# A graph-network layer on one core: two message buffers with the radial layers between the pair sums, the shift packed into the destination word, the self part kept in the record table's space

## Chip, cores and metric

One core of one Trainium2 chip runs the whole program. The metric is the device time of one execution in microseconds (us). The engines are TensorE (PE, with its weight loads as PEld), VectorE (DVE), ScalarE (ACT), GpSimd (POOL) and SyncE (SP), which only issues DMAs here.

## What is computed

The layer is a message-passing step on 6,250 nodes of 128 features (32 scalars and 32 vectors of 3) and 200,000 edges sorted by destination. Cut to what matters:

```python
h = relu(layernorm(x))
rbf = cut(d) * sin(k*pi*d/6) / (k*pi*d/6)          # 8 functions of the edge's length d, zero for d > 6
weight = silu(silu(rbf @ fc_w1) @ fc_w2) @ fc_w3   # 8 -> 64 -> 64 -> 4 x 32, scaled
l1_s, l1_v = linear(h)                             # per node, 32 scalars and 32 x 3
gs, gv = l1_s[src], l1_v[src]                      # gathered for each edge
msg_s = [w00*gs*sh0, w11*dot(gv, sh1)/sqrt(3)]
msg_v = [w01*gs*sh1, w10*gv*sh0]
agg = segment_sum(msg, dst) / clip(count(dst), 1)
out = x + sc(h) + tanh(agg_s @ alpha_w) * linear2(agg)
```

With the given data about one edge in eight has a length of at most 6; the others give a zero message and count only in the mean. The kernel therefore makes lists of the edges that matter.

## The kernel before

**Two lists.** The edges are cut into two parts: part 0 of 125 rows x 776 edges and part 1 of 125 rows x 824 edges. `list_rows(q)` on DVE marks in each row the listed edges (within the cutoff, or last of a destination's run without one) and works out by how many places each listed edge has to move so that the list has no holes (`shift`). The move is done in `STEPS` passes: pass k moves by 2^k every element whose bit k of `shift` is set. For part 0 only edge numbers are moved (in 16 bits), and POOL later fetches the 32-byte records from `rec_tab` by indirect DMA (`first_records`, 96 of them in 12 groups of 8). For part 1 the payload itself moves: `pay4` (4 words, the harmonics) and `pay3` (3 words: distance, source packed with the run's count, destination + 1), each by one copy_predicated for each of the ten passes (lines 822 and 823) under the mask `took`. Lines 818 (bit), 819 (move), 821 (took, written to PSUM) and 824 (new shift) are the bookkeeping of a pass. After the passes lines 828, 833 and 835 zero what lies behind the row's end, and `place_b` (line 1230, PE) puts the seven words of each row at their place in the list by matmuls with a one-hot; `placed_out` (lines 854 to 865, DVE) turns the result into records, and SP writes them to `rec_list`.

**Work between the passes.** `between(k)` puts other DVE work behind pass k: `norm` (the layer norm's scale of some batches of nodes, lines 749 and 750), `add_self` (line 758: the part `sc(h)` is added to `base`), and the first steps of groups 0 and 1 of the loop. Beside the passes PE and ACT work through 13 batches of nodes: transposition, centring, squares, and `lin1` (line 1266), whose result ACT scales and copies into `lss` (line 595) and sends to `l1_tab`. `lss` has two slots, so batch B waits until `add_self` has taken batch B-2.

**The loop.** The list is worked off in groups of 1,024 edges (`G` = 8 tiles of 128); with this data there are 25. `edge_loop` runs turns of two groups; `half(i, s)` is group g = 2i + s, with s the buffer. Turn counts come from a register, by loops of 64, 32, 16, 8, 4, 2 and 1 turns behind branches: here 8 + 2 + 1 turns and three halves behind them. In a half the engines have this order (each engine runs its own program in order and waits on semaphores):

- DVE: `messages(g)` (lines 975 to 994, ten operations; they need the gathered rows, the layers' result `ps_w` and ACT's `gsh0`), `windows(g+1)` (956 to 963; needs PE's `first_dst`), `one_hot_of(g+1)` (998), four loads of window starts into registers, `add_sum` 0 (1003, adds 128x432 of PSUM to the aggregate), `spans`, `radial(g+2)` (924 to 936; writes the gather's indices `src_g`), `add_sum` 1, `basis(g+2)` (941 to 950; needs ACT's sines), `add_sum` 2 and 3.
- PE: `first_dst(g+1)` (1318), four pair sums (1328 and 1331: ten matmuls each; sum q needs `add_sum` q-2), `outside(g+1)` (1323) behind the first, then the whole `radial_mlp(g+2)`: transposition (1298), first layer (1301), second (1304), third (1310), with an ACT operation between each two.
- ACT: `times_first(g+1)` (636, eight operations; waits for the gathered rows), `sines(g+2)` (650, 652), copy of the transposition (656), `hot_copy(g+1)` (666), and the two Silu of the layers (660, 662).
- POOL: `sources(g+2)`, eight indirect DMAs of 128 rows each (472), once `src_g` is written and `messages(g)` is done.
- SP: the load of the records of group g+4 once `radial(g+2)` is done.

There is one `msg`, one `hot16` and one `cnt16` buffer. `messages(g+1)` can't start before the last pair sum of g has been read, which `add_sum` 3 of g, ahead of it on DVE, ensures.

**Before and behind the loop.** The aggregate lies in `big`, whose space holds the record table and the list work first, so ACT zeroes it in two pieces (627 ahead of the loop's layers, 671 after line 835). Behind the loop PE projects the aggregate (1403), DVE adds (1183), SP writes the output.

## Time and profile before

| What | us |
|---|---|
| median of 3 runs (lowest, highest) | 660.74 (655.75, 662.18) |
| the profiled execution, its own time | 658.81 |
| span of its trace, first to last instruction | 657.1 |
| DVE busy | 474.3 (72%) |
| PE busy | 417.3 (64%) |
| POOL busy | 320.0 (49%) |
| ACT busy | 210.9 (32%) |
| mean granted TensorE clock (1 = 2.4 GHz) | 0.815 |

The span is 1.7 us shorter than the execution's own time; the sum of the prediction is made in the span's time and the 1.7 us are added. A busy share is a mean over stages; in the windows by stage one sees which engine is full in which. In a timeline the number in brackets is how long the engine stood idle ahead of the row, and who released it; "issue" there means that nothing shown by the profile was waited for (branches, loads of registers).

### The profile page before, as it was taken

Reading aid. Unit: us, or ns where it says so; the run is one execution under the profiler, and the core shown is the slowest. Engines: PE = TensorE matmul, PEld = TensorE weight load, DVE = VectorE, ACT = ScalarE, POOL = GpSimd, SP = SyncE. Lnnn points to the kernel's source line nnn. Section 1 sums busy time; section 2 is a strip of 40 time slices with the busy share of each in tenths; the row PEclk is TensorE's granted clock in tenths of the full one; section 3 lists DMA queues with packets and bytes.
Section 4 is the critical chain, followed back from the end, with each engine's and each line's share of the span. In section 5 each row is a group of like instructions: output and inputs, shape, how many; then the busy total and the mean of one; then the engine's idle time right before and its main releaser. Section 6 shows DMA issues by size and latency. Waiting matters only on the chain.

```text
span 657.1 us, 8525 instructions
## 1 busy us (share of the span) xinstructions
PE 417.3 (64%) x2183; PEld 329.4 (50%) x2183; DVE 474.3 (72%) x1095; ACT 210.9 (32%) x478; POOL 320.0 (49%) x336
## 2 busy tenths in 40 slices
PE   0523858570058927778677677777758677776495
PEld 0312645450036926556566555655547565554495
DVE  7988799999995147776777766667666786776345
ACT  3411434435114123333333333333333333333000
POOL 4006777777748006464645645465544454644000
PEclk9956576865556959797988897989797997979688
DMA  9970212221110011111111111111111111111024
GB/s 202 365 172 3 43 36 42 40 54 37 25 28 10 5 37 41 30 46 30 45 31 35 44 30 42 26 42 30 38 38 36 36 36 32 40 32 32 2 60 139
DMA packets 38936, 34.38 MB, mean 52 GB/s; under 512 B 15517, under 2 KB 34563, under 8 KB 38513
## 3 DMA queue, kind: packets, MB, share of 16 engines
q0 software_dynamic: 9472, 13.52, 9.2%
q1 hardware_dynamic: 22396, 13.96, 8.9%
q10 hardware_dynamic: 7020, 6.35, 3.0%
q8 instruction: 20, 0.33, 0.2%
q14 instruction: 28, 0.23, 0.1%
HBM read 23.32 MB, written 10.43 MB: 51 GB/s over the span
## 4 chain that ended last, share of the span: by engine, by line
DVE 31%; PE 26%; issue 16%; POOL 10%; ACT 7%; DMA 5%; DVEq 4%; POOLq 0%; ACTq 0%
POOL hT L472 9%; PE ps L1310 7%; DMA hT<-l_tab,src_g 5%; DVE work L823 5%; PE ps L1328 4%; PE ps L1304 4%; ACT work L636 3%; PE ps L1403 3%; DVEq L1125 3%; PE ps L1230 3%; PE ps L1301 2%; DVE work L822 2%; DVE big L819 2%; DVE big L824 2%; DVE ps L821 2%
## 5 line engine op out<-in xcount | busy, mean ns | idle before, releaser
L472 POOL DMA_INDIRECT hT<-l_tab,src_g x200 | 206.9, 1035 | 206.9 <-DVE src_g L926 151.3
L1328 PE MATMUL ps<-work 128*128 128x144 f32 x800 | 131.9, 311 | 53.0 <-DVE big L1003 25.2
L1328 PEld LDWEIGHTS ps<-work 128*128 128x128 f32 x800 | 111.8, 203 | 62.3 <-DVE big L1003 33.6
L477 POOL DMA_INDIRECT rec_st<-rec_tab,ids x96 | 105.5, 1099 | 72.8 <-DVE ids L876 43.8
L636 ACT ACTIVATE work<-hT,recw 128x128 f32<-128x128 f32 x200 | 61.1, 388 | 143.7 <-DMA hT<-l_tab,src_g 122.0
L1003 DVE TENSOR_TENSOR big<-big,ps 128x432 f32 x100 | 60.5, 605 | 49.5 <-PE ps L1331 37.3
L1310 PE MATMUL ps<-w,work 128*128 128x256 f32 x200 | 71.8, 522 | 17.2 <-ACT work L662 17.2
L1310 PEld LDWEIGHTS ps<-w,work 128*128 128x128 f32 x200 | 49.7, 261 | 54.2 <-ACT work L662 45.5
L1266 PE MATMUL ps<-wl,hT 128*128 128x256 f32 x98 | 36.6, 519 | 32.9 <-ACT lss L595 32.9
L1304 PE MATMUL ps<-work,w 128*128 128x512 f32 x50 | 37.4, 839 | 17.2 <-ACT work L660 17.2
L822 DVE COPY_PREDICATED work<-ps,work 125x4092 f32<-125x4092 int32 (+9 forms) x10 | 43.0, 4302 | 0.3
L1266 PEld LDWEIGHTS ps<-wl,hT 128*128 128x128 f32 x98 | 21.6, 250 | 42.6 <-ACT lss L595 40.6
L975 DVE TENSOR_TENSOR work<-hT,recw 128x768 f32<-128x768 f32 x25 | 24.0, 958 | 26.0 <-issue 25.1
L595 ACT ACTIVATE lss<-ps,a_norm 128x256 f32<-128x256 f32 x49 | 22.2, 476 | 48.3 <-DVE base L758 23.7
L1301 PE MATMUL ps<-rbfT,w 64*128 64x128 f32 x200 | 31.9, 305 | 9.0 <-ACT rbfT L656 9.0
L1298 PE MATMUL ps<-ident,rbf 128*64 128x128 f32 x25 | 7.0, 282 | 43.3 <-DVE rbf L950 43.3
L1301 PEld LDWEIGHTS ps<-rbfT,w 64*128 64x128 f32 x200 | 26.6, 204 | 14.4 <-ACT rbfT L656 14.4
L998 DVE TENSOR_TENSOR work<-iota,dloc 128x1152 f32<-128x1152 f32 x25 | 33.8, 1351 | 0.0
L823 DVE COPY_PREDICATED work<-ps,work 125x3069 f32<-125x3069 int32 (+9 forms) x10 | 32.4, 3244 | 0.0
L1331 PE MATMUL ps<-work,cnt 128*128 128x144 bf16 x200 | 29.7, 231 | 0.0
L666 ACT ACTIVATE work<-work 128x1152 bf16<-128x1152 f32 x25 | 28.8, 1151 | 0.9 <-DVEq L1152 0.9
L662 ACT ACTIVATE work<-ps 128x512 f32<-128x512 f32 x25 | 14.9, 597 | 39.6 <-PE ps L1304 39.6
(194 smaller groups left out, 669.3 us busy)
## 6 DMA issues: line engine op xcount, KB each, us to landing
hT<-l_tab,src_g POOLq DMA_INDIRECT x200, 2.6
base<-in_x SPq DMA_DIRECT2D x4, 768.0 KB, 13.5
l_tab<-lss ACTq DMA_DIRECT2D x12, 256.0 KB, 2.3
rec_tab<-big ACTq DMA_DIRECT2D x1, 2716.0 KB
out_x<-base SPq DMA_DIRECT2D x6, 448.0 KB
rec_st<-rec_tab,ids POOLq DMA_INDIRECT x96, 2.4
work<-in_edge_attr SPq DMA_DIRECT2D x1, 1442.0 KB
big<-in_edge_attr SPq DMA_DIRECT2D x1, 1358.0 KB
```

What stands on the lines that cost most here:

```text
L472: po.indirect_dma_start(gath[:, s, t, :], None, l1_tab, bass.IndirectOffsetOnAxis(src_g[:, s, t:t + 1], 0)).then_inc(s_gat[s], 16)
L477: po.indirect_dma_start(rec_st[:, g, REC * t:REC * t + REC], None, rec_tab, bass.IndirectOffsetOnAxis(ids[:, G * g + t:G * g + t + 1], 0)) ...
L636: ins = nc.scalar.activation(gsh0[:, t, :], gath[:, s, t, :], ACT.Copy, scale=recw[:, s, t, SH:SH + 1])
L822: did(v.copy_predicated(pay4[:, 0:w - far, :], took[:, 0:w - far].unsqueeze(2).broadcast_to([ROWS, w - far, W4]), pay4[:, far:w, :]))
L823: did(v.copy_predicated(pay3[:, :, 0:w - far], took[:, 0:w - far].unsqueeze(1).broadcast_to([ROWS, W3, w - far]), pay3[:, :, far:w]))
L998: return v.tensor_tensor(hot[:, s, :, :], iota[:, :].unsqueeze(1).broadcast_to([P, G, WIN]), dloc[:, s, :].unsqueeze(2).broadcast_to([P, G ...
L1003: return v.tensor_tensor(part, part, ps_s[q % 2], ALU.add)
L1266: mm(ps_ls[b % 2], node, wl[:, :], start=True, stop=True).then_inc(s_lp, 1)
L1301: last = mm(ps_z[:, P * j:P * (j + 1)], w1[:, j, :], rbfT[:, :], start=True, stop=True)
L1304: mm(ps_z, w2[:, :], h1[:, :], start=True, stop=True).then_inc(s_z2, 1)
L1310: last = mm(ps_w[s][:, 2 * j:2 * j + 2, :], h2[:, P * j:P * (j + 1)], w3[:, :, :], start=True, stop=True)
L1328: mm(ps_s[q % 2][:, c, :], msg[:, 2 * q + t, P * c:P * (c + 1)], hot[:, s, 2 * q + t, :], start=(t == 0), stop=(t == 1))
```

## The change

**List of part 1.** The remaining shift is packed above the destination in the third word of `pay3` (`dst_shift`, as an integer: shift times 2^13 plus destination + 1), so it moves with the payload. A pass is then one operation that takes bit 13 + k of that word into `took`, and the two copies; lines 818, 819, 821 and 824 of before are gone for part 1 (part 0 keeps its own). Behind the passes a mask `kept` is made once, and the seven words are zeroed behind the row's end one by one, each with its own count of `s_pay`; `place_b` waits for the word that it needs. `placed_out` is divided: ACT reads the three pieces out of PSUM (`placed_read`), DVE unpacks.

**Self part.** `lin1`'s two halves are written by one ACT operation into `big`: the half for `l1_tab` into a ring of two slots, the self half into `self_part`, both in the space of the record table (so ACT waits for the table's DMA first). The `add_self` operations between the passes are gone; two big ones (128x3072 and 128x3200) stand behind the list. ACT's zeroing of `big` is in five pieces and later.

**First groups.** The steps of groups 0 and 1 sit behind earlier passes (4, 6, 7, 8 in place of 5, 8, 9), and `messages(0)` runs ahead of the loop.

**The loop.** `msg`, `hot16` and `cnt16` have two buffers; `gsh0` takes the space of `xT` and `sq`, `dot1` and `dot2` are one. In a half `messages(g+1)` now stands between `add_sum` 1 and 2 of g, `radial(g+2)` at the head; on PE the layers of g+2 stand between and behind the pair sums; on ACT `times_first(g+1)` stands behind `sines(g+2)`. The first 11 turns are one loop without a branch around it (`FIXED`), and the number of groups of part 1 is at least 12.

The core of the diff:

```diff
+MIN_B = 12
+FIXED = (LEAD + MIN_B - 2) // 2
+assert 2 * (FIXED + sum(TURNS)) + 3 >= GROUPS and LEAD >= 4 and MIN_B <= TB // G
...
+
+        def lin1_to(b):
+            start = b % (2 * XB) * C
+            step = SELF + b * C - start
+            return big[:, start:start + 2 * step].rearrange("p (k n) -> p k n", k=2)[:, :, 0:C]
 
...
-        dot1, dot2 = carve(G, MUL), carve(G, MUL)
-        msg = carve(G, 2 * C)
...
+        msg0 = sb("msg0", [P, G, 2 * C])
+        msg = [msg0[:, :, :], carve(G, 2 * C)]
+        hot16 = [hot16_0, carve(G * WIN // 2).bitcast(BF16).rearrange("p (t n) -> p t n", t=G)]
...
+            with engine.Fori(0, fixed) as k:
+                turn(k)
...
+            engine.reg_mov(done, fixed)
...
-            with engine.If(loops_n >= MANY):
+            with engine.If(loops_n > fixed):
                 for length in TURNS:
-                    if length >= MANY:
-                        some(length)
+                    some(length)
             engine.sem_inc(step, 1)
-            for length in TURNS:
...
                     act.wait_ge(s_lp, b + 1)
-                    nc.scalar.activation(lss[:, B % 2, b % XB, :], ps_ls[b % 2], ACT.Copy, scale=a_norm[:, b:b + 1]).then_inc(s_lsb, 1)
+                    nc.scalar.activation(lin1_to(b), ps_ls[b % 2].rearrange("p (k c) -> p k c", k=2), ACT.Copy, scale=a_norm[:, b:b + 1]).then_inc(s_lsb, 1)
                 act.wait_ge(s_lsb, last)
-                act.dma_start(l1_v[:, first:last, :], lss[:, B % 2, 0:last - first, 0:C]).then_inc(s_ltab[B % 2], 16)
+                act.dma_start(l1_v[:, first:last, :], l1_ring[:, B % 2, 0:last - first, :]).then_inc(s_ltab[B % 2], 16)
 
             def lin_weights():
...
-            act.wait_ge(s_rtab, 48)
-            nc.scalar.memzero(big[:, 0:TABLE_END]).then_inc(s_zero, 1)
-            late_weights()
 
...
-            act.wait_ge(s_pay, 2)
-            nc.scalar.memzero(big[:, TABLE_END:FC * AGGW]).then_inc(s_zero, 1)
+            late_weights()
+            act.wait_ge(s_lists, 1)
+            nc.scalar.memzero(big[:, SELF_END:place_at]).then_inc(s_zero, 1)
+            nc.scalar.memzero(big[:, place_end:FC * AGGW]).then_inc(s_zero, 1)
...
-            act.wait_ge(s_placed, 1)
             times_first(0, 0, 0)
...
+            act.wait_ge(s_pay, 1)
+            nc.scalar.memzero(big[:, place_at:place_end]).then_inc(s_zero, 1)
+            for k in range(2):
+                act.wait_ge(s_ltab[k], 16 * ((NXB + 1 - k) // 2))
+            for k in range(2):
+                act.wait_ge(s_base, k + 1)
+                nc.scalar.memzero(big[:, 0:SELF_HALF] if k == 0 else big[:, SELF_HALF:SELF_END]).then_inc(s_zero, 1)
...
+                act.wait_ge(s_plp, 2 * c + 1)
+                nc.scalar.activation(rec_b[:, :, SH:SH + W4], ps_b4.rearrange("p f t -> p t f"), ACT.Copy).then_inc(s_plr, 1)
+                act.wait_ge(s_plp, 2 * c + 2)
+                nc.scalar.activation(packed[:, :, :], ps_b3[:, 1:3, :], ACT.Copy).then_inc(s_plr, 1)
+                nc.scalar.activation(rec_b[:, :, 0], ps_b3[:, 0, :], ACT.Copy).then_inc(s_plr, 1)
+                act.wait_ge(s_plr, PLR * c + PLR)
...
+                if ahead:
+                    sines(g + 2)
...
                 if following:
                     times_first(g + 1, 1 - s, i + s)
                 if ahead:
-                    sines(g + 2)
-                    first_layer_in(g + 2)
+                    first_layer(g + 2)
+                if following:
                     hot_copy(g + 1, 1 - s)
...
+                if ahead:
+                    second_layer(g + 2)
...
+                    v.scalar_tensor_tensor(out=dst_shift[:, PAD:PAD + n], in0=shift[:, PAD:PAD + n], scalar=float(2 ** 13), in1=pay3[:, 2, PAD:PAD + n],
+                                           op0=ALU.mult, op1=ALU.add).then_inc(s_lists, 1)
+                    dve.wait_ge(s_lists, 1)
...
-                    link(v.tensor_scalar(bit[:, far:w], shift[:, far:w], k, 1, ALU.logical_shift_right, ALU.bitwise_and))
-                    link(v.tensor_tensor(move[:, far:w], bit[:, far:w], shift[:, far:w], ALU.mult))
                     if q == 1:
-                        link(v.tensor_tensor(took[:, 0:w - far], move[:, far:w], shift[:, 0:w - far], ALU.is_ge))
+                        link(v.tensor_scalar(took[:, 0:w - far], dst_shift[:, far:w], 13 + k, 1, ALU.logical_shift_right, ALU.bitwise_and))
                         did(v.copy_predicated(pay4[:, 0:w - far, :], took[:, 0:w - far].unsqueeze(2).broadcast_to([ROWS, w - far, W4]), pay4[:, far:w, :]))
-                        did(v.copy_predicated(pay3[:, :, 0:w - far], took[:, 0:w - far].unsqueeze(1).broadcast_to([ROWS, W3, w - far]), pay3[:, :, far:w]))
-                    link(v.tensor_tensor(shift[:, 0:w - far], shift[:, 0:w - far], move[:, far:w], ALU.max))
-                    if q == 1:
...
-                    v.scalar_tensor_tensor(out=pay4[:, :, :], in0=bit[:, 0:w].unsqueeze(2).broadcast_to([ROWS, w, W4]), scalar=0.0, in1=pay4[:, :, :],
-                                           op0=ALU.is_gt, op1=ALU.mult).then_inc(s_pay, 1)
-                    v.scalar_tensor_tensor(out=pay3[:, :, :], in0=bit[:, 0:w].unsqueeze(1).broadcast_to([ROWS, W3, w]), scalar=0.0, in1=pay3[:, :, :],
-                                           op0=ALU.is_gt, op1=ALU.mult).then_inc(s_pay, 1)
+                    link(v.scalar_tensor_tensor(out=kept, in0=place[:, 0:w], scalar=end_place[:, 0:1], in1=dst_shift, op0=ALU.is_lt, op1=ALU.mult))
+                    for f in range(W4):
+                        v.scalar_tensor_tensor(out=pay4[:, :, f], in0=kept, scalar=float(2 ** 13) - 0.5, in1=pay4[:, :, f],
+                                               op0=ALU.is_gt, op1=ALU.mult).then_inc(s_pay, 1)
+                    for f in range(W3):
+                        v.scalar_tensor_tensor(out=pay3[:, f, :], in0=kept, scalar=float(2 ** 13) - 0.5, in1=pay3[:, f, :] if f < 2 else kept,
+                                               op0=ALU.is_gt, op1=ALU.mult).then_inc(s_pay, 1)
...
+                v.tensor_single_scalar(unpacked[:, 0:2, :], packed[:, :, :], 2 ** 13 - 1, ALU.bitwise_and).then_inc(s_unp, 1)
+                v.tensor_single_scalar(unpacked[:, 2, :], packed[:, 0, :], 13, ALU.logical_shift_right).then_inc(s_unp, 1)
+                dve.wait_ge(s_unp, UNP * c + 2)
+                v.tensor_scalar(last_dst[:, :], unpacked[:, 1, :], 0.0, after_last[:, 0:1], ALU.is_equal, ALU.mult).then_inc(s_unp, 1)
+                v.tensor_copy(rec_b[:, :, SRC], unpacked[:, 0, :]).then_inc(s_unp, 1)
+                v.tensor_copy(rec_b[:, :, CNT], unpacked[:, 2, :]).then_inc(s_unp, 1)
...
-                if k == 5:
+                if k == 4:
                     radial(0, 0, 0, own)
-                if k == 8:
+                if k == 6:
                     basis(0, 0, own, first=True)
-                    hot_tiles_b(0)
                     radial(1, 1, 0, own)
-                if k == 9:
                     windows(0, 0)
+                if k == 7:
                     one_hot_of(0, 0)
                     spans(0, 0)
+                    hot_tiles_b(0)
+                if k == 8:
                     basis(1, 1, own)
...
+            dve.wait_ge(s_lsb, NBLK)
+            for lo, hi in ((0, NBLK // 2), (NBLK // 2, NBLK)):
+                v.tensor_tensor(base[:, lo:hi, :], base[:, lo:hi, :], self_part[:, lo:hi, :], ALU.add).then_inc(s_base, 1)
+            messages(0, 0, 0, own)
...
-                messages(g, s, i, own)
+                if ahead:
+                    radial(g + 2, s, i + 1, own)
                 if following:
                     windows(g + 1, 1 - s)
+                start = [dve.value_load(win0_i[0:1, s, q:q + 1], min_val=0, max_val=N - 1) for q in range(NPAIR)]
+                add_sum(g, s, 0, start[0])
+                if ahead:
+                    basis(g + 2, s, own)
+                if following:
                     one_hot_of(g + 1, 1 - s)
-                start = [dve.value_load(win0_i[0:1, s, q:q + 1], min_val=0, max_val=N - 1) for q in range(NPAIR)]
-
-                add_sum(g, s, 0, start[0])
+                add_sum(g, s, 1, start[1])
                 if following:
                     spans(g + 1, 1 - s)
-                if ahead:
-                    radial(g + 2, s, i + 1, own)
-                add_sum(g, s, 1, start[1])
-                if ahead:
-                    basis(g + 2, s, own)
+                    messages(g + 1, 1 - s, i + s, own)
                 add_sum(g, s, 2, start[2])
                 add_sum(g, s, 3, start[3])
...
+                sum_of(1)
+                if following:
+                    outside(g + 1)
+                if ahead:
+                    rbf_in(g + 2)
+                sum_of(2)
+                if ahead:
+                    first_layer(g + 2)
+                sum_of(3)
+                if ahead:
+                    second_layer(g + 2)
+                    first_dst(g + 2, s)
+                    third_layer(g + 2, s)
                 with pe.If(span > 0):
                     far_windows(s)
                 pe.sem_inc(s_pe, 1)
-                if ahead:
-                    radial_mlp(g + 2, s, False)
```

What stands where, as the built programs have it. First VectorE in the first pass of part 1's list and behind it; `big` holds the 16-bit rows, `work` the payload and, in the changed kernel, `dst_shift`; `ps` is the mask `took`. Before:

```order
L818 TENSOR_SCALAR big<-big 125x1023
L819 TENSOR_TENSOR big<-big 125x1023
L821 TENSOR_TENSOR ps<-big 125x1023
L822 COPY_PREDICATED work<-ps,work 125x4092
L823 COPY_PREDICATED work<-ps,work 125x3x1023
L824 TENSOR_TENSOR big<-big 125x1023
L749 RECIPROCAL rstd<-std 128x4
L750 TENSOR_TENSOR a_norm<-a_in,rstd 128x4
L758 TENSOR_TENSOR base<-base,lss 128x512 x2
```

VectorE in the changed kernel, from the packing operation on:

```order
L846 SCALAR_TENSOR_TENSOR work<-big,work 125x824
L853 TENSOR_SCALAR ps<-work 125x1023
L854 COPY_PREDICATED work<-ps,work 125x4092
L855 COPY_PREDICATED work<-ps,work 125x3x1023
L788 RECIPROCAL rstd<-std 128x4
L789 TENSOR_TENSOR a_norm<-a_in,rstd 128x4
```

Three of the six operations of a pass and the additions of the self part have gone, and one operation ahead of all passes has come.

TensorE in the loop: the layers of group g+2 (`rbf`, `rbfT`, `h1` and `h2` in `work`), then the next half with its pair sums (128x144). Before:

```order
L1298 MATMUL ps<-ident,rbf 64x128
L1301 MATMUL ps<-rbfT,w 128x128 x4
L1304 MATMUL ps<-work,w 128x512
L1310 MATMUL ps<-w,work 128x256 x4
L1317 REGISTER_ALU
L1318 MATMUL ps<-recw,first_row 128x4
L1366 ISA
L1368 TENSOR_LOAD span_i
L1368 ISA x2
L1371 ISA
L1328 MATMUL ps<-work 128x144 x4
L1331 MATMUL ps<-work,cnt 128x144 x2
```

TensorE in the changed kernel, from the transposition behind the second pair sum on:

```order
L1329 MATMUL ps<-ident,rbf 64x128
L1414 REGISTER_ALU
L1370 MATMUL ps<-work,msg 128x144 x4
L1373 MATMUL ps<-work,cnt 128x144 x2
L1334 MATMUL ps<-rbfT,w 128x128 x4
L1414 REGISTER_ALU
L1370 MATMUL ps<-work,msg 128x144 x4
L1373 MATMUL ps<-work,cnt 128x144 x2
L1339 MATMUL ps<-work,w 128x512
L1359 REGISTER_ALU
L1360 MATMUL ps<-recw,first_row 128x4
L1346 MATMUL ps<-w,work 128x256 x4
```

The third and fourth pair sum now stand between the transposition, the first and the second layer, and `first_dst` ahead of the third layer.

ScalarE in a half of the loop: the eight scalings of gathered rows (`hT` is the gather's buffer), sines, copy of the transposition, copy of the one-hot, two Silu. Before:

```order
L636 ACTIVATE work<-hT,recw 128x128 x8
L650 ACTIVATE sinv<-frac 128x64
L652 ACTIVATE cosv<-dc,half_pi 128x8
L656 ACTIVATE rbfT<-ps 64x128
L666 ACTIVATE work<-work 128x1152
L660 ACTIVATE work<-ps 128x512
L662 ACTIVATE work<-ps 128x512
```

ScalarE in the changed kernel:

```order
L662 ACTIVATE sinv<-frac 128x64
L664 ACTIVATE cosv<-dc,half_pi 128x8
L668 ACTIVATE rbfT<-ps 64x128
L643 ISA
L647 ACTIVATE xT_sq<-hT,recw 128x128 x8
L672 ACTIVATE work<-ps 128x512
L680 ACTIVATE work<-work 128x1152
L676 ACTIVATE work<-ps 128x512
```

The scalings, which wait for the gather, no longer stand ahead of the sines and the transposition's copy.

## Rows read from the trace of the kernel before

**Rows 1.** Windows by stage; columns: window, its length, busy us (instructions), clock, DMA share, GB/s.

```profile
75.30:194.30 119.00, 59.17 (x216) 41.18 (x216) 116.48 (x115) 47.33 (x93) 86.60 (x85) 0.66 0.19 38
...
208.30:230.20 21.90, 20.33 (x113) 20.14 (x111) 2.23 (x9) 8.50 (x2) 4.72 (x5) 0.99 0.04 5
...
236.30:620.60 384.30, 275.97 (x1531) 217.35 (x1531) 266.23 (x770) 127.08 (x331) 190.88 (x184) 0.87 0.14 34
620.60:657.10 36.50, 24.83 (x200) 24.27 (x200) 17.28 (x80) 1.68 (x8) 0.00 (x0) 0.89 0.33 91
```

**Rows 2.** Who waited for whom, 245 to 600 us: total, times, longest.

```profile
DVE big L1003 <- PE ps L1331: 27.2, 31, 2.0
DVE win_i L956 <- PE ps L1318: 24.6, 13, 3.7
...
DVE cut L941 <- ACT cosv L652: 15.6, 9, 2.5
...
ACT work L636 <- DMA hT<-l_tab,src_g: 115.0, 22, 8.0
```

**Rows 3.** Timeline of VectorE in the loop: start, length, what, idle before.

```profile
421.76 0.96 DVE L975 TENSOR_TENSOR work<-hT,recw 128x768 f32<-128x768 f32 x1 [0.83 <-issue]
...
436.73 0.96 DVE L975 TENSOR_TENSOR work<-hT,recw 128x768 f32<-128x768 f32 x1 [0.36 <-issue]
...
502.59 0.96 DVE L975 TENSOR_TENSOR work<-hT,recw 128x768 f32<-128x768 f32 x1 [0.69 <-issue]
...
507.33 0.20 DVE L994 SCALAR_TENSOR_TENSOR cnt<-recw,cnt 128x8 bf16<-128x8 f32 x1
...
508.97 0.16 DVE L956 CAST win_i<-ps 128x4 int32<-128x4 f32 x1 [1.44 <-PE ps L1318]
...
512.23 0.60 DVE L1003 TENSOR_TENSOR big<-big,ps 128x432 f32 x1 [1.35 <-PE ps L1331]
...
516.26 0.60 DVE L1003 TENSOR_TENSOR big<-big,ps 128x432 f32 x1 [0.30 <-PE ps L1331]
...
518.03 0.96 DVE L975 TENSOR_TENSOR work<-hT,recw 128x768 f32<-128x768 f32 x1 [1.16 <-issue]
```

**Rows 4.** Groups of VectorE's instructions, 75 to 207.5 us: count, busy us, mean ns, idle.

```profile
L821 DVE TENSOR_TENSOR ps<-big 125x1023 int32<-125x1023 int16 (+9 forms) x10 | 11.3, 1132 | 0.3
L758 DVE TENSOR_TENSOR base<-base,lss 128x512 f32<-128x512 f32 (+1 forms) x13 | 8.1, 663 | 0.2
L819 DVE TENSOR_TENSOR big<-big 125x1023 int16<-125x1023 int16 (+9 forms) x10 | 6.6, 657 | 0.3
L824 DVE TENSOR_TENSOR big<-big 125x1023 int16<-125x1023 int16 (+9 forms) x10 | 6.2, 622 | 0.0
...
L818 DVE TENSOR_SCALAR big<-big 125x1023 int16<-125x1023 int16 (+9 forms) x10 | 4.4, 435 | 0.1
```

**Rows 5.** Timeline of all engines from the last pass to the loop.

```profile
188.28 0.29 DVE L818 TENSOR_SCALAR big<-big 125x512 int16<-125x512 int16 x1
...
194.32 0.16 DVE L956 CAST win_i<-ps 128x4 int32<-128x4 f32 x1
...
198.06 0.23 DVE L950 TENSOR_TENSOR rbf<-sinv,rcut 128x64 f32<-128x64 f32 x1
...
208.27 20.36 PE L1230 MATMUL ps<-work 125*128 125x128 f32 x112
...
236.33 0.96 DVE L975 TENSOR_TENSOR work<-hT,recw 128x768 f32<-128x768 f32 x1 [6.12 <-issue]
```

**Rows 6.** TensorE's third layer in two neighbouring halves, and the clock there.

```profile
408.98 3.78 PE L1310 MATMUL ps<-w,work 128*128 128x256 f32 x8 [0.69 <-ACT work L662]
...
424.23 1.99 PE L1310 MATMUL ps<-w,work 128*128 128x256 f32 x8 [0.69 <-ACT work L662]
...
408.00:410.00 2.00, 1.31 (x4) 0.50 0.25 66
424.00:426.00 2.00, 1.77 (x8) 1.00 0.25 64
```

192 lines of the change are left out of this document (97 added, 95 removed).

## The prediction, made blind

> **What bounds the kernel now.** I read the windows by stage first, then the waits inside the loop, then the timelines of one half of the loop and of the way into it. The windows [rows 1] cut the span of 657.1 us: the passes over part 1's list take 119.0 us with DVE at 116.5 busy, so DVE alone bounds them. Then PE places the list, 21.9 us with DVE at 2.2: PE bounds that, and DVE is free. The loop takes 384.3 us for 25 groups, 15.4 a group, and there nobody is full: DVE is busy 266.2 us, that is 10.6 a group, PE 276.0, POOL 190.9. The stage behind it, 36.5 us, isn't touched by the change.
>
> Who waits in the loop [rows 2]: DVE for the pair sums (27.2 us), for the matmul behind `windows` (24.6), for ACT's sines (15.6); ACT for the gathered rows, 115.0 us in 22 waits. The last is the root. ACT's program has the scalings of gathered rows ahead of the sines; while it waits for the gather, the sines, the copy of the transposition and so the three layers of g+2 wait, PE has them all ahead of its next pair sums, and DVE stands. Part of what is printed as a wait for PE is DVE's own: 1.35 us ahead of the first `add_sum` of each half is the four loads of window starts.
>
> What DVE needs when nobody makes it wait comes from one half [rows 3]: from 502.59 to 518.03, 15.44 us. Of these 1.44 and 0.30 are waits, 13.70 remain. That half ends with 1.16 of issue; in the long loop it is 0.83 and 0.36 in turn, 0.60 on average. So DVE needs 13.70 - 1.16 + 0.60 = 13.1 us a group, 2.3 less than it gets now. Within this the ten operations of `messages` take from 502.59 to 507.53, 4.9 us.
>
> **The passes.** Removed for part 1: lines 818, 819, 821 and 824, in ten passes 4.4 + 6.6 + 11.3 + 6.2 = 28.5 us [rows 4]. Added: one operation a pass which reads a 32-bit word and writes the mask to PSUM. The trace has no such one. Nearest by operation is line 818 (one source, 16 bits, 435 ns on average, 4.4 in all), nearest by size and by destination line 821 (1,132 ns, 11.3 in all). I take line 821, since width and destination are its; ends 4.4 and 12.5. The copies stay as they are; the second is now waited for by itself, about 0.05 each, 0.5 in all. Together -28.5 + 11.3 + 0.5 = -16.7.
>
> The row for 16 bits against the row for PSUM is the whole question of this price. The Trainium skill (VectorE: DVE Perf Modes, "Why PSUM operands drop a tier") says that any operand in PSUM keeps a 32-bit operation at one element a cycle. By that the upper end is right and the term is -16.7; without it the mask would come at half the price and the term would be near -22.
>
> `add_self` leaves the passes: 13 operations, 8.1 us busy [rows 4], 7.8 with their overlaps. The same 6,272 columns are added in two pieces while PE places the list; DVE is free there for nearly 20 us [rows 1], `messages(0)` (4.9) fits in too, so they cost nothing; without that cover they would cost the 8 and the 5. The packing operation adds 1.2 and a wait of 0.1 in the plan.
>
> **From the passes to the placing.** Today the second group's layers start when `basis(1)` ends at 198.29 [rows 5], behind all passes, and PE begins to place at 208.27, 10.0 later; DVE's masks are ready by then. Now `basis(1)` stands ahead of the last pass, which takes 194.32 - 188.28 = 6.0 us, 4.7 after the saving in it. A `first_dst` of about 0.6 is new in PE's queue. So PE begins at 208.3 - 16.7 - 7.8 + 1.3 - 4.7 + 0.6 = 181.0. DVE must have the first word by then: `basis(1)` ends at 170.4, then the last pass 4.7, `kept` and the first word about 2.5: 177.6. The other words come every 1.2 us, faster than PE takes them (20.4 us for seven). Placing ends at 201.4.
>
> Then ACT reads PSUM (about 0.7) and DVE unpacks (1.3, and 0.2 between them); today DVE does both between 228.6 and 230.2 [rows 1, 5]. That gives 203.6. ACT is new in this path, and behind the layers it has all 19,272 columns of `big` to zero. In 208.3 to 230.2 it was busy 8.5 us, nearly all with 9,960 of them [rows 1], so 16 to 17 us, plus scalings and a copy, from about 179: about 200. That is a tie; I take nothing, with up to 3 us late in the range. The table's DMA, for which ACT now waits ahead of its first `lin1` copy, was issued long before; nothing.
>
> Into the loop DVE today needs 6.12 us of issue [rows 5], a row of skipped branches and jumps. There are fewer now; I take 4.5, ends 2 and 6.1. The loop begins at 208.1 in place of 236.3: **-28.2**.
>
> **The loop.** On DVE the same operations remain. What changes is who has to wait. At the head of half g DVE does `radial(g+2)` and `windows(g+1)`; the `first_dst` which the latter needs now ran in the half before. The pair sums 0 and 1 have been computed meanwhile, because `messages(g)` was done half a half earlier, in the other buffer. `basis(g+2)` comes one `add_sum` after the sines were made possible, and the sines no longer stand behind a wait for the gather. `one_hot` covers PE's sum 2 and `messages(g+1)` covers sum 3, the three layers and ACT's steps between them. So no wait of DVE has to remain.
>
> Is another engine late then? PE: 276.0 us over 25 groups at a mean clock of 0.87 [rows 1] are 11.0 a group, 9.6 at full clock. In its chain stay one hand-over to ACT of 0.69 [rows 6] ahead of the third layer and about 1.5 of other gaps (my estimate): 11.8, below 13.1. POOL: 190.9/23 = 8.3 busy and 8 x 0.3 between its issues, 10.7. The gather of g+2 starts with half g, and is needed by ACT a whole half and some 5 us later, 18 us; 10.7 and about 3.5 to land are 14. POOL, queued behind `messages(g)`, is not held: that was done half a half before `src_g`. ACT is busy 5.1. SP loads records two halves ahead. So DVE is the bound; I take 13.6 a group, 0.5 above its own sum for hand-overs that don't match.
>
> 23 full halves: 312.8. The next has no `radial` and `basis`, about 11.5; the last has only its four sums, about 6; leaving the loop once costs about 4 of jumps. Together 334.3 against 384.3: **-50.0**.
>
> **The sum.** 657.1 - 28.2 - 50.0 = 578.9 us of span, and 1.7 around it: 580.6, predicted as 581. That is the profiled execution's time (658.81) less 12%; the median of the runs shown, 660.74, lies 1.9 above that execution, inside their scatter.
>
> **Rival 1: the clock takes the gain back.** The third layer took 3.78 us in one half and 1.99 in the next, where the granted clock was 0.50 and 1.00, 1.2 and 2.4 GHz [rows 6]. At a mean clock c PE needs 9.6/c + 2.2: 13.1 are reached at c = 0.88, and at 0.73 the loop is back at today's 15.4. Then 23 x 1.8 = 41 us more: 622. For it: the layers are cut in pieces between the sums, each with a short stop for ACT or DVE, and today's mean is 0.87. Against it: most of today's low stretches follow the waits for the gather, which go, and PE's share rises from 11.0 of 15.4 to 9.6 of 13.6 at full clock.
>
> The Trainium skill (TensorE: Matmul & The Clock Gate, "A second HAM failure mode: psum-queue depth-cycling") tells of a kernel whose matmul engine, pausing shortly and often between groups of matmuls, went to and fro between the levels. By that rule interleaving would hurt and the time be this rival's 622; the trace so far shows the low level behind the longer stops.
>
> **Rival 2: the nodes' chain bounds the passes.** `norm` between passes 1 to 4 takes two batches each, and a pass is now some 9.6 us. The chain of ACT and PE was held by `add_self` and is free now, but at the clock of 0.66 in that stage [rows 1] two batches may need more than a pass. 59.2 us of PE and 47.3 of ACT in 119 bound it: if the chain ran serially DVE would lose up to some 20, I price it at 12: 593.
>
> **Rival 3: slower than before.** TensorE stays mostly at 1.2 GHz in the whole loop because no stretch of sums is long any more. Place: PE's chain in each half, all of it now between DVE's sums. 9.6/0.6 + 2.2 = 18.2 a group, 23 x 4.6 = 106 more: 687. It decides from 17.1 a group (where the 80 us are eaten up), a mean clock of 0.64. The trace never shows a whole half like that, so it's small.
>
> **Rival 4: the loop doesn't move.** A wait that I haven't seen ties `messages(g+1)` to something late, the gather for instance, and the loop stays at 15.4 at any clock: 622 too.
>
> **How the numbers follow.** Forecast 0.67 (own range 565 to 600), rival 1 0.13, rival 2 0.10, rival 4 0.07, rival 3 0.03. The range goes down to 563 (13.1 a group saves 11.5, a cheaper mask 6) and up to 614, a group of 15.0. A measurement of this kernel tells about 1% from no change. Faster by over 1%: all but rival 3 and an accident, 0.95; within 1%: 0.02; slower: 0.03.
>
> **What would show it.** In the changed profile: the mask operation near 1.1 us; no `add_self` between passes; placing begun near 181 and the loop near 208; in the loop DVE with hardly a wait for PE or ACT, a distance of 13.6 between neighbouring `messages`, ACT's wait for the gather without anyone behind it, PE's clock above 0.87. Wrong would be: DVE idle ahead of `add_sum` 0 (PE late: rival 1, with the clock's row beside it), ahead of `norm` (rival 2), or ahead of the first operation of `messages` (rival 4).

## The result and the profile after

The changed kernel takes 603.33 us (median of 4 runs, 600.93 to 605.09), the kernel before 660.0 beside it (655.75 to 662.18): ratio 0.9146, 95% interval 0.9086 to 0.9207. That is faster, and inside the range, but the gain is 57 us where the forecast had 79. The profiled execution has a span of 603.0 us where the sum gave 578.9: 24 us are missing. Of the kernel with the spread loads, further down, one run of four (584.82 us) was a slow one and is left out of its median.

Windows by stage of the changed kernel (window, length, busy us and instructions of PE, PEld, DVE, ACT and POOL, clock, DMA share, GB/s), to be held against [rows 1]:

```profile
77.40:174.90 97.50, 58.26 (x227) 41.06 (x227) 95.37 (x83) 37.62 (x88) 73.81 (x78) 0.74 0.21 43
174.90:204.00 29.10, 25.65 (x126) 23.90 (x126) 25.53 (x27) 22.64 (x21) 26.06 (x10) 0.89 0.09 20
204.00:567.00 363.00, 286.67 (x1530) 240.64 (x1528) 257.43 (x760) 124.71 (x331) 199.88 (x192) 0.81 0.15 38
567.00:603.00 36.00, 24.82 (x200) 24.27 (x200) 17.35 (x81) 1.67 (x8) 0.00 (x0) 0.88 0.33 92
```

The loop begins at 204.0 (forecast 208.1, before 236.3), so the way to it gained 32.4 and not 28.2. The loop takes 363 us (forecast 334.3, before 384.3): it gained 21, not 50. So all that is missing, 28.8 us, is missing in the loop, and 4 us of it came back ahead of it.

VectorE's groups of the changed kernel, 75 to 205 us (busy, mean ns, idle), beside [rows 4]:

```profile
L853 DVE TENSOR_SCALAR ps<-work 125x1023 int32<-125x1023 int32 (+9 forms) x10 | 11.2, 1118 | 0.2
L869 DVE SCALAR_TENSOR_TENSOR work<-work 125x1024 f32<-125x1024 f32 x4 | 8.0, 2090 | 0.0
L872 DVE SCALAR_TENSOR_TENSOR work<-work 125x1024 f32<-125x1024 f32 x3 | 3.5, 1264 | 0.0
```

The new mask (line 853) costs 11.2 us, forecast 11.3. The groups of lines 818, 819, 821, 824 and `add_self` are gone.

Timeline of the way into the loop (start, length, what, idle before), beside [rows 5]; first PE's rows, then ACT's, then DVE's:

```profile
176.43 3.78 PE L1346 MATMUL ps<-w,work 128*128 128x256 f32 x8 [0.69 <-ACT work L676]
180.29 20.52 PE L1261 MATMUL ps<-work 125*128 125x128 f32 x112
...
197.28 0.58 ACT L704 ACTIVATE rec_b<-ps 128x512 f32<-128x512 f32 x1
...
201.55 0.29 DVE L889 TENSOR_SCALAR unpacked<-packed 128x256 int32<-128x256 int32 x1 [2.44 <-ACT rec_b L707]
...
203.97 0.20 DVE L955 COPY recw<-rec 128x64 f32<-128x64 f32 x1 [0.93 <-DVE rec_b L896]
```

PE places from 180.29 (forecast 181.0) to 200.81. ACT was through with its zeroing at 197.3, so that tie cost nothing. DVE unpacks to 203.05. Then it enters the loop after 0.93 us, where 4.5 stood in the sum and 6.12 in the kernel before.

Waits inside the loop of the changed kernel, 204 to 567 us (total, times, longest), beside [rows 2]:

```profile
DVE big L1034 <- PE ps L1373: 44.0, 18, 4.5
DVE big L1034 <- issue: 32.0, 12, 3.3
DVE recw L955 <- issue: 17.7, 22, 3.7
...
ACT xT_sq L647 <- DMA hT<-l_tab,src_g: 0.9, 1, 0.9
```

ACT's wait for the gather fell from 115.0 us to 0.9: the mechanism of the change works. But DVE still stands ahead of the adding of sums, 76 us in 30 waits. By the first row that is TensorE's doing (the sign named for rival 1), by the second nobody's. The timelines decide how these rows are to be read, VectorE first, TensorE below it:

```profile
254.69 0.60 DVE L1034 TENSOR_TENSOR big<-big,ps 128x432 f32 x1 [4.49 <-PE ps L1373]
...
413.58 0.20 DVE L955 COPY recw<-rec 128x64 f32<-128x64 f32 x1 [0.89 <-issue]
...
415.18 0.17 DVE L994 SCALAR_TENSOR_TENSOR excess<-dloc,beyond 128x8 f32<-128x8 f32 x1
417.96 0.60 DVE L1034 TENSOR_TENSOR big<-big,ps 128x432 f32 x1 [2.60 <-issue]
...
419.22 1.35 DVE L1029 TENSOR_TENSOR work<-iota,dloc 128x1152 f32<-128x1152 f32 x1
...
427.83 0.20 DVE L955 COPY recw<-rec 128x64 f32<-128x64 f32 x1 [0.41 <-issue]
...
432.25 0.60 DVE L1034 TENSOR_TENSOR big<-big,ps 128x432 f32 x1 [2.64 <-PE ps L1373]
...
249.64 3.71 PE L1346 MATMUL ps<-w,work 128*128 128x256 f32 x8 [0.47 <-ACT work L676]
...
412.37 1.24 PE L1370 MATMUL ps<-work,msg 128*128 128x144 f32 x8
413.44 0.29 PE L1373 MATMUL ps<-work,cnt 128*128 128x144 bf16 x2
...
431.38 0.29 PE L1373 MATMUL ps<-work,cnt 128*128 128x144 bf16 x2
```

In the half that begins at 413.58, sum 0 was finished at 413.7, yet `add_sum` 0 started at 417.96, 2.6 us after `windows` had ended. Between the two stand the four loads of window starts, which run on DVE's own sequencer. Their rows, one set for 100 loads (min/median/max in ns):

```profile
L1156 DVEq TENSOR_LOAD <-win_i x100: 296/304/626, 205.6 to 561.8; - x100
L1156 DVEq FUSED_REGOPS  x100: 183/183/196, 205.9 to 562.1; - x100
L1156 DVEq SEQ_ASSERT  x100: 23/23/29, 206.2 to 562.4; - x100
```

Three steps, 0.51 us together, 0.65 with what lies between them; four loads are 2.6. In the kernel before `one_hot` (1.35 us) stood ahead of them, and 1.35 was left in view [rows 3]; now `windows` does, whose operations of 0.15 us cover nothing. That is theory A: 1.25 us a half more than the forecast's floor has, 24 x 1.25 = 30. Theory B was rival 1: TensorE is late, by its chain or its clock (0.81 here, 0.87 before).

The half that begins at 427.83 has the same gap, 2.64, put down to PE, though sum 0 was done at 431.67 and four loads behind `windows` (429.61) end at about 432.2: the loads were last there too. In three halves the gap is 4.5. There the third layer ran at the low clock (3.71 us at 249.64, 1.99 otherwise; granted clock 0.52), the sum came later than the loads, and 1.9 us each are TensorE's. With smaller ones of 0.2 to 0.5, about 7 of the 76 us are TensorE's in this profile, by the excess over 2.6 (an estimate from these rows).

### The profile page after: what moved, and what is told of

Its sections match the earlier page's. It is cut to its first block, busy times and chain, and to the rows that moved or that the text cites. A ratio compares the mean times of both kernels' runs of the same rounds, so it can differ in the third digit from the quotient of the medians.

```text
span 603.0 us, 8395 instructions
## 1 busy us (share of the span) xinstructions
PE 423.1 (70%) x2183; PEld 349.7 (58%) x2183; DVE 458.2 (76%) x1057; ACT 209.3 (35%) x484; POOL 327.4 (54%) x336
## 4 chain that ended last, share of the span: by engine, by line
DVE 44%; PE 28%; issue 17%; DVEq 8%; ACT 1%; POOL 1%; POOLq 0%; ACTq 0%
PE ps L1370 9%; DVEq L1156 5%; DVE work L855 5%; DVE big L1034 4%; PE ps L1346 4%; PE ps L1457 3%; PE ps L1261 3%; PE ps L1334 3%; PE ps L1339 3%; DVE work L854 2%; DVE work L1006 2%; DVE msg L1016 2%; DVE msg L1020 2%; DVE ps L853 2%; DVE work L1012 1%
## 5 line engine op out<-in xcount | busy, mean ns | idle before, releaser
L485 POOL DMA_INDIRECT hT<-l_tab,src_g x200 | 223.1, 1116 | 143.5 <-DVE src_g L957 87.0
L490 POOL DMA_INDIRECT rec_st<-rec_tab,ids x96 | 95.9, 999 | 72.8 <-DVE ids L907 43.8
L1034 DVE TENSOR_TENSOR big<-big,ps 128x432 f32 x100 | 60.3, 603 | 79.4 <-PE ps L1373 44.0
L1370 PE MATMUL ps<-work,msg 128*128 128x144 f32 x416 | 90.7, 382 | 12.2 <-issue 6.9
L1370 PEld LDWEIGHTS ps<-work,msg 128*128 128x128 f32 x416 | 77.9, 262 | 20.1 <-issue 10.2
L1346 PE MATMUL ps<-w,work 128*128 128x256 f32 x200 | 58.5, 443 | 13.6 <-ACT work L676 13.6
L647 ACT ACTIVATE xT_sq<-hT,recw 128x128 f32<-128x128 f32 x200 | 61.1, 388 | 0.9 <-DMA hT<-l_tab,src_g 0.9
L1370 PE MATMUL ps<-work 128*128 128x144 f32 x384 | 57.4, 294 | 0.1
L1370 PEld LDWEIGHTS ps<-work 128*128 128x128 f32 x384 | 51.0, 191 | 3.2 <-DVE big L1034 0.3
L1334 PE MATMUL ps<-rbfT,w 64*128 64x128 f32 x200 | 41.7, 370 | 0.7 <-ACT rbfT L668 0.7
L607 ACT ACTIVATE big<-ps,a_norm 128x256 f32<-128x256 f32 x49 | 21.9, 478 | 35.7 <-DVE a_norm L789 25.9
L1373 PE MATMUL ps<-work,cnt 128*128 128x144 bf16 x200 | 33.2, 254 | 0.0
```

The costliest lines, as they stand in the source:

```text
L485: po.indirect_dma_start(gath[:, s, t, :], None, l1_tab, bass.IndirectOffsetOnAxis(src_g[:, s, t:t + 1], 0)).then_inc(s_gat[s], 16)
L490: po.indirect_dma_start(rec_st[:, g, REC * t:REC * t + REC], None, rec_tab, bass.IndirectOffsetOnAxis(ids[:, G * g + t:G * g + t + 1], 0)) ...
L647: ins = nc.scalar.activation(gsh0[:, t, :], gath[:, s, t, :], ACT.Copy, scale=recw[:, s, t, SH:SH + 1])
L1034: return v.tensor_tensor(part, part, ps_s[q % 2], ALU.add)
L1334: last = mm(ps_z[:, P * j:P * (j + 1)], w1[:, j, :], rbfT[:, :], start=True, stop=True)
L1346: last = mm(ps_w[s][:, 2 * j:2 * j + 2, :], h2[:, P * j:P * (j + 1)], w3[:, :, :], start=True, stop=True)
```

## Experiments

The ratio is to the kernel before on the same chip. The first four experiments ran on one chip, the others on two more, so kernels of different chips are best held against each other by their ratios.

**The changed kernel again.**

> The changed kernel once more, so that the next three stand beside it on one chip. Every theory: 603 us, a loop of 14.2 to 14.7 us a half in the half where PE is at full clock, 16.5 in some.

603.23 us, ratio 0.9175 (0.9104 to 0.9247). This is the base of the next three. In the first profile of this kernel most halves were about 14.2 and 14.7 to 14.9 us in turn, three of them 16.53; in this second one four are 16.5 to 16.7.

**one_hot ahead of the loads.**

```diff
                 if following:
                     windows(g + 1, 1 - s)
+                if following:
+                    one_hot_of(g + 1, 1 - s)
                 start = [dve.value_load(...) for q in range(NPAIR)]
                 add_sum(g, s, 0, start[0])
                 if ahead:
                     basis(g + 2, s, own)
-                if following:
-                    one_hot_of(g + 1, 1 - s)
```

> one_hot_of(g+1) is put ahead of the four loads of window starts, as it stood before the change; nothing else. Theory A (the loads themselves: four register loads of 0.66 us stand right behind windows, whose operations are too short to cover them, so DVE idles 2.6 us a half in place of 1.35): the gap ahead of add_sum 0 falls to about 1.35, a half by 1.25, the loop by 24 x 1.25 = 30, the time to 573. Theory B (TensorE is late with pair sum 0, by its chain of layers or its clock): the gap ahead of add_sum 0 isn't the loads', add_sum 0 comes when it came, one_hot fills part of the gap and another wait takes its place behind; the time stays within 603 +- 3, or grows since basis is later.

581.85 us, ratio 0.8865 (0.8797 to 0.8933): 21 us less than the changed kernel, by two lines changing places. VectorE's timeline of this kernel:

```profile
228.11 0.96 DVE L1006 TENSOR_TENSOR work<-hT,recw 128x768 f32<-128x768 f32 x1 [3.98 <-DMA hT<-l_tab,src_g]
...
415.70 0.60 DVE L1034 TENSOR_TENSOR big<-big,ps 128x432 f32 x1 [1.55 <-PE ps L1373]
...
424.76 0.20 DVE L955 COPY recw<-rec 128x64 f32<-128x64 f32 x1 [0.89 <-issue]
429.15 0.60 DVE L1034 TENSOR_TENSOR big<-big,ps 128x432 f32 x1 [1.34 <-issue]
```

The gap of 2.6 is 1.34, as theory A said. Theory B's "603, or more" is out. But 9 of the 30 us didn't come, so theory A's 573 is missed too. 4.0 of them are one wait for the gather at the start of the loop (first row), which the changed kernel doesn't have. For the rest, in other halves the gap now ends with TensorE, as in the second row, and some halves wait for it behind `messages` as well.

**Each load near its use.**

```diff
-                start = [dve.value_load(...) for q in range(NPAIR)]
-                add_sum(g, s, 0, start[0])
                 ...
+                first = start(0)
+                add_sum(g, s, 0, first)
+                second = start(1)
                 ...
                     one_hot_of(g + 1, 1 - s)
-                add_sum(g, s, 1, start[1])
+                third, fourth = start(2), start(3)
+                add_sum(g, s, 1, second)
```

> Each window start is loaded near its use: the first ahead of add_sum 0, the second behind it, the third and fourth behind one_hot; the order of the operations is that of the changed kernel. Theory A: only the first load (0.66 us) stays uncovered, a half falls by up to 1.95, the loop by up to 47, to 556; if TensorE's chain (11.8 us a half at full clock, 13.3 to 14 at the mean clock of 0.81 to 0.87) bounds then, less is gained, 565 to 580, and the gaps stand ahead of add_sum 2 and 3 in place of add_sum 0. Theory B: 603 +- 3 with the gap ahead of add_sum 0 as long as before, put down to TensorE.

577.90 us, ratio 0.8793 (0.872 to 0.8865). Against the kernel above that is no clear difference, though 0.7 us less of loads is in view. The 47 us of theory A alone are missed by half, and the time is that of the second branch of the expectation (TensorE bounds what is left); only the place isn't: the gaps are ahead of `add_sum` 0, 1.93 us at 390.47 and 3.28 at 363.59, where 0.75 is the load alone.

**Half of the pair sums left out.**

```diff
-                    for t in range(2):
-                        mm(ps_s[q % 2][:, c, :], ..., start=(t == 0), stop=(t == 1))
+                    for t in range(1):
+                        mm(ps_s[q % 2][:, c, :], ..., start=(t == 0), stop=True)
```

> The pair sums leave out every second tile's messages (8 of the 16 matmuls of 128x144 in fp32), about 2.4 us less of TensorE a half at full clock; the output lacks them. Theory A: DVE's idle time is its own, so the time hardly falls: only the halves in which TensorE ran at 1.2 GHz (16.5 us in place of 14.5, three to five of them) come down, 594 to 603. Theory B: TensorE is late, so each half falls by 1.5 to 2.4: 545 to 567.

The output lacks the messages of every second tile. 599.81 us, ratio 0.9146 (0.9073 to 0.9218): no clear difference. TensorE was given 8 matmuls less in every half, no half of 16.5 is left, and DVE's gap stayed:

```profile
412.11 0.60 DVE L1034 TENSOR_TENSOR big<-big,ps 128x432 f32 x1 [2.60 <-issue]
...
426.31 0.60 DVE L1034 TENSOR_TENSOR big<-big,ps 128x432 f32 x1 [2.64 <-issue]
```

With that theory B is out as what sets the pace of the changed kernel, from both sides. Of the row `DVE big L1034 <- PE ps L1373` above most is the loads' time, put down to PE; TensorE's own are the three gaps of 4.5 and little more.

**Both edits.** `one_hot` ahead of `add_sum` 0, two loads behind it, one behind `add_sum` 0 and one behind `add_sum` 1.

> Both edits of the first two: one_hot ahead of add_sum 0 with two loads behind it, the third load behind add_sum 0, the fourth behind add_sum 1. No load stays uncovered, so DVE's own sum of a half is 14.25 - 2.6 = 11.6. Theory A1 (DVE's own time still counts): another 0.66 x 24 = 16 less than with the loads spread, 563. Theory A2 (TensorE has become the bound: 11.8 a half at full clock, and it drops to half its clock for some 7 us in about half of the halves, each drop costing 1.5 to 2.9): the gap ahead of add_sum 0 is TensorE's now and the time stays near 578, 573 to 583.

571.95 us, ratio 0.8684 (0.8608 to 0.8759): 10 less than with `one_hot` moved alone, and 1 below the range of theory A2. The median also lies 6 under the spread kernel's, but there the intervals overlap. Ahead of `add_sum` 0 no load is in view any more; the gaps that are left there, up to 2.6 us, end with TensorE. Its timeline in this kernel, one half and the next:

```profile
374.63 0.27 PE L1335 MATMUL ps<-ident,rbf 128*64 128x128 f32 x1 [0.61 <-DVE rbf L981]
374.76 1.24 PE L1376 MATMUL ps<-work,msg 128*128 128x144 f32 x8
...
376.06 1.16 PE L1340 MATMUL ps<-rbfT,w 64*128 64x128 f32 x8
...
386.90 0.27 PE L1335 MATMUL ps<-ident,rbf 128*64 128x128 f32 x1 [2.37 <-DVE rbf L981]
387.04 1.24 PE L1376 MATMUL ps<-work 128*128 128x144 f32 x8
...
388.33 2.02 PE L1340 MATMUL ps<-rbfT,w 64*128 64x128 f32 x8
390.29 2.29 PE L1376 MATMUL ps<-work 128*128 128x144 f32 x8
```

After a stop of 0.61 the first layer takes 1.16 us, after one of 2.37 it takes 2.02, and the next sum 2.29 in place of 1.25: 1.2 GHz in place of 2.4 (granted clock 0.51 from 388.4 to 390.3, 1.00 from 376 to 378). From 220 to 500 us the stop is 2.2 to 2.4 us long in 13 halves and 0.6 to 0.7 in 8. The first layer was slower in 8 of the 13 and in none of the 8. In the changed kernel the long stop is 3.65 us, since the loads are in it, and the first layer took 2.07 behind all eleven of them from 205 to 510 us. Is it the stop?

**Filling the stop.** The kernel with the spread loads, and in PE's program:

```diff
                 if ahead:
+                    for _ in range(FILL):   # 8
+                        mm(ps_fill, ident[:, :], ones[:, 0:P], start=True, stop=True)
                     rbf_in(g + 2)
```

> The kernel with the loads spread, and 8 matmuls more in TensorE's queue ahead of each transposition of rbf, where TensorE stands 2.0 us in every other half before its clock falls to 1.2 GHz; they write a part of PSUM that nobody reads then. If that stop leads to the fall of the clock: the falls go, the halves of 14.1 us come down to 12.6, the mean granted clock rises above 0.9 and the time falls by 12 x 1.4 = 17 to 562. If it doesn't: the time stays at 578, or rises by up to 25 x 1.1 = 27 to 605 where TensorE bounds.

564.69 us, ratio 0.8603 (0.8538 to 0.8669), 13 less than the same kernel without them (ratio 0.8793), with more work on the engine that was late. Windows 204 to 520 us of the kernel with both edits and no filling, and below it of this one:

```profile
204.00:520.00 316.00, 257.28 (x1472) 217.64 (x1470) 255.55 (x743) 124.34 (x331) 194.05 (x194) 0.87 0.16 43
```

```profile
204.00:520.00 316.00, 278.53 (x1865) 235.92 (x1864) 258.39 (x755) 123.31 (x331) 194.79 (x192) 0.98 0.16 43
```

The granted clock is 0.98 in place of 0.87, and from 248 to 479 us the halves are 12.57 and 13.1 in turn without an exception. So work in the stop keeps the clock from falling. Whether it is the length of the stop or the work added as such isn't told apart by these runs.

**The filling alone, in the changed kernel.**

> The changed kernel with the 8 filling matmuls alone, the loads left where they are. It sizes the clock's part in the miss. In its trace four halves take 16.5 us in place of 14.5 and some third layers 3.7 in place of 1.99: if the clock's falls cost only that, 8 to 10 us go: 594, at a mean clock above 0.9. If the clock costs more in the changed kernel than these halves show, up to the 24 us of the whole miss: 580. If nothing: 603.

600.84 us, ratio 0.911 (0.9069 to 0.9152): within the uncertainty of the changed kernel's (2 us less by the medians; I had expected 8 to 10). The clock from 204 to 567 us rose from 0.81 to 0.94, the three halves of 16.53 are gone (14.17 and 14.76 in turn), and the gap ahead of `add_sum` 0 is 2.60 to 2.64 in every half: the loads alone set it. The profiles show where the rest went. The 20 halves from 218 us on took 292.9 us against 296.2, though one of them has a wait of 3.46 us for the gather, at 229.45, which the changed kernel hasn't. Without it about 6.7 us would have shown, an estimate from these figures.

**All together.** Both edits with 8 and with 4 filling matmuls.

> All loads covered (one_hot ahead of add_sum 0) and the 8 filling matmuls. The shortest halves of the kernel with both edits were 12.2 and 12.7 in turn, those of the filled one 12.6 and 13.1. If DVE bounds: 24 x 0.4 = 10 less than 564.7: 555. If TensorE does, which has 9.6 + 1.1 of work at full clock and its stops: 562 to 568, with idle time ahead of add_sum 2 and 3.

> The same with 4 filling matmuls, half as much to do for TensorE. If 8 were too many: below the run with 8 by up to 10. If the filling has to cover the whole stop to hold the clock: between that run and 572, with some halves of 14 us left.

557.27 us, ratio 0.8448 (0.8404 to 0.8491), and 556.35, ratio 0.8436 (0.8397 to 0.8474): the same. Neither branch of the second expectation came. With 4 the granted clock is 0.96 from 204 to 516 us, where it was 0.87 without filling. Halves of 12.2 and 12.7 us in turn, from 255 to 486 us without an idle stretch ahead of the adding: DVE's own sum. Either beats both kernels: 102 us below the one before and 46 below the changed one, by where the loads stand and four matmuls. Late next is POOL at the start of the loop, whose queue still holds records for the list (to 214 us); DVE's timeline in the run with 8:

```profile
226.92 1.01 DVE L1007 TENSOR_TENSOR work<-hT,recw 128x768 f32<-128x768 f32 x1 [4.95 <-DMA hT<-l_tab,src_g]
```

**The loop's order alone taken back.** `messages(g)` at the head of half g, PE's layers behind the four sums, ACT's scalings ahead of the sines, and all of the list part as changed.

> The order of before inside the loop on all engines (messages(g) at the head of half g, radial and basis behind add_sum 0 and 1, TensorE's layers behind all four sums, ACT's scalings of gathered rows ahead of the sines, first_dst at TensorE's head); both message buffers and all of the list part stay as changed. Theory: the loop goes back to 384 us (15.4 a half), by the waits for the gather; it begins at 204 as now, so 204 + 384 + 36 = 624 and 1.7: 626. Rival: the loop of the changed kernel is shorter by its entry and jumps, not by the order: it stays at 363 and the time at 603.

624.19 us, ratio 0.949 (0.9414 to 0.9566), expected 626. DVE starts `messages(0)` at 203.61 and ends its last adding at 585.4: 382 us. ACT's waits, 245 to 560 us, show the root back:

```profile
ACT xT_sq L647 <- DMA hT<-l_tab,src_g: 95.1, 19, 8.0
```

So the two parts of the change add up: list part and entry 35 us (658.8 to 624.2), loop order 21 (to 603.2). This kernel has `one_hot` ahead of the loads, as before the change. Against the changed loop with `one_hot` there too (581.85) the order alone is worth 42 us: the loads took back half of it.

**The outer loop's branches.** `edge_loop` as before the change, a branch for each power of two, instead of a first stretch of fixed length:

> The outer loop as before the change: no fixed first stretch, a branch for each power of two from 64 down. Theory: DVE's idle time at the entry of the loop goes from 0.93 back to about 6, and each further stretch has its own gap of 1 to 2; but inside the changed loop these also stand at other places of the other engines: 5 to 8 us more, 608 to 611. Rival: the gap is hidden by something else on the path and the time stays at 603.

607.94 us, ratio 0.922 (0.9178 to 0.9262); the interval overlaps the changed kernel's. The gap itself is plain in DVE's timeline:

```profile
208.98 0.20 DVE L958 COPY recw<-rec 128x64 f32<-128x64 f32 x1 [6.00 <-issue]
```

6.00 in place of 0.93: 5.1 us.

**The mask in SBUF.**

```diff
-        took = ps[0:ROWS, 6:8, :].rearrange("p k n -> p (k n)").bitcast(I32)
+        took = msg0[:, :, :].rearrange("p t c -> p (t c)")[0:ROWS, 0:1024].bitcast(I32)
```

> The mask of a pass is written to SBUF (in the space of the first message buffer) instead of PSUM, and both predicated copies read it there; int32 as before. If the destination in PSUM sets its rate, the mask takes 0.6 instead of 1.23 us a pass, ten passes 6 less: 597. If 32 bits and the integer operation set it, 1.2 as now and 603. The copies may get faster or slower by their mask's place: the operation took 4.3 us on average, and 10% of them would be 7 us.

656.51 us, ratio 0.9993 (0.9951 to 1.0034): the whole gain of the change is gone, 53 us, and both expectations missed. The mask did get cheaper (6.8 us for ten, not 11.2). VectorE's copies of this kernel took as long as ever, but look at what POOL did beside them; DVE's rows first, then POOL's:

```profile
78.15 4.93 DVE L854 COPY_PREDICATED work<-msg,work 125x4092 f32<-125x4092 int32 x1
82.98 3.87 DVE L855 COPY_PREDICATED work<-msg,work 125x3069 f32<-125x3069 int32 x1
...
79.23 8.40 POOL L490 DMA_INDIRECT rec_st<-rec_tab,ids  x1 [0.31 <-issue]
87.93 1.02 POOL L490 DMA_INDIRECT rec_st<-rec_tab,ids  x1 [0.30 <-issue]
```

And POOL in the changed kernel, with the mask in PSUM:

```profile
78.85 0.95 POOL L490 DMA_INDIRECT rec_st<-rec_tab,ids  x1 [0.31 <-issue]
80.10 0.95 POOL L490 DMA_INDIRECT rec_st<-rec_tab,ids  x1 [0.30 <-issue]
```

An issue begun behind the first copy's start, at 79.23, ends at 87.63, just behind the second copy's end at 86.85. From 77 to 175 us POOL gets through 34 issues instead of 79, and DVE pays later, in one row of its waits:

```profile
DVE work L1006 <- DMA hT<-l_tab,src_g: 49.9, 1, 49.9
```

The Trainium skill (SBUF — State Buffer, "Who interferes with whom") says that a VectorE instruction with two inputs in SBUF takes its second through the read interface that it shares with GpSimd, and so contends with a GpSimd instruction that reads SBUF; the shared pair is locked, not divided. By that the mask in PSUM leaves GpSimd alone and the mask in SBUF doesn't; these rows agree, 0.95 against 8.40. I weighed PSUM only as a price for DVE.

The changed kernel has such a stretch itself, behind the passes. VectorE runs seven zeroing products and the two additions of the self part there, all with both inputs in SBUF, and beside them one issue of POOL's takes 16.63 us:

```profile
176.18 8.04 DVE L869 SCALAR_TENSOR_TENSOR work<-work 125x1024 f32<-125x1024 f32 x4
...
187.47 6.80 DVE L1138 TENSOR_TENSOR base<-base,big 128x3072 f32<-128x3072 f32 x2
...
179.34 16.63 POOL L485 DMA_INDIRECT hT<-l_tab,src_g  x1 [0.30 <-issue]
```

The same section infers that a `tensor_tensor` does not stop the making of descriptors, as that needs only the write interface; here the issue stood through both additions, and the measurement decides. No run takes these operations away, so that they are the cause is read from the rows and not shown by an experiment. It puts POOL's queue back by about 16 us and would explain why the gather is late at the start of the loop in the faster kernels (3.98, 3.46 and 4.95 us above).

## Why the prediction was right, and where not

- **The passes**: right. The term of the mask 11.3, measured 11.2, and 6.8 with the mask in SBUF, so its place in PSUM is what sets the rate; `norm` was never late (DVE busy 95.4 of 97.5), so rival 2 is out.
- **From the passes to the placing**: right within a microsecond (180.3 for 181.0). Wrong in a detail without effect: "The other words come every 1.2 us" holds for the three of `pay3` (1.26), the four of `pay4` take 2.09 each; PE takes 2.9 for a word, so nobody waited. ACT was through at 197, before the placing's end. That the additions of the self part "cost nothing" holds for VectorE; the 16.63 us of POOL beside them stood in no term.
- **The entry**: the term "I take 4.5, ends 2 and 6.1" was mis-sized; it is 0.93, outside its own bounds. The first stretch of the loop has a fixed count now, so no branch is taken before the first half at all: 6.00 with branches in the experiment. That is most of the 4 us which came back.
- **The loop**: the mechanism was right (ACT's wait for the gather 0.9 us; the order alone is worth 21, and 42 with the loads covered as before, where 50 were forecast) and the floor wrong. The step is "So DVE needs 13.70 - 1.16 + 0.60 = 13.1 us a group", with "On DVE the same operations remain". I had read "1.35 us ahead of the first `add_sum`" as the price of the four loads, where it was the part that `one_hot` didn't cover of 2.6. The change moves `one_hot` behind them: the floor is 14.3, and 24 x 1.25 = 30 stands against the 28.8 that the loop lacks. Shown by experiment are 21 of them: with `one_hot` back the time is 581.85, with halves of 13.7 from the second to the twenty-first, 13.5 without the one that waits for the gather, where 13.6 was forecast.
- **Rival 1**: its sign came (DVE idle ahead of `add_sum` 0, mean clock 0.81 for "above 0.87"), its price not: with the clock at 0.94 the changed kernel is 2 us faster, with half of the sums left out 3, neither told from nothing. The rule of the Trainium skill (TensorE: Matmul & The Clock Gate, "A second HAM failure mode: psum-queue depth-cycling") describes a clock that goes to and fro with short stops between groups of matmuls. These traces agree for stops of 2 us and more, and not for those of 0.4 to 0.7, behind which no first layer was slow. By it the time would have been this rival's 622, and the runs show why it wasn't: most of the low stretches lay beside DVE's loads, which were later still. Once those are covered the clock is worth 13 to 16 us (577.90 to 564.69, 571.95 to 556.35).
- **Rivals 3 and 4**: out. The mean half is 14.8 us, not 17 and more, and `messages` waits for nobody in the changed kernel.

The range reached to 614 for a group of 15.0, and the halves came to 14.8: it held, but for a reason that wasn't among those it was built from, and with 4 us of the entry's error taken off the loop's. That the time lies in the range is in so far luck.

## What to carry to other kernels

A register load is work of the engine's sequencer and costs its time only where no long operation runs beside it: read a gap as what its cover left over, and when an operation moves, ask what it was covering. A row that puts a wait down to another engine is checked by when that engine was done; here it was done 0.6 us before the end of a gap of 2.64, as long as the gap of the neighbouring half for which it was done 4 us early, and leaving out half of its work changed nothing. The place of an operand (the mask in PSUM) can be there for an engine that isn't in the instruction.

## What the hardware showed that I had not expected

- Four register loads on VectorE's queue are 2.6 us, 0.65 each, and lie beside a running operation.
- In the kernel with both edits TensorE's granted clock fell behind 8 of 13 stops of 2.2 to 2.4 us and behind none of 0.6 to 0.7, and four matmuls of 128x128 in fp32, whose result nobody uses, put into that stop held it (0.96 from 204 to 516 us) and took 16 us off the time, though 1.2 to 1.5 us of stop were left.
- With the mask in SBUF a copy_predicated of fp32 stops GpSimd's issue of an indirect DMA until both copies in a row have ended (8.40 us for 0.95), though VectorE itself is hardly slower for it (33.4 against 32.4 us for the ten of `pay3`). Beside seven products and two additions with both inputs in SBUF one issue took 16.63 us.
- A zeroing product on four words that lie interleaved takes 2.09 us for 1,024 elements; on words laid apart it takes 1.26.
